# Shared FFN of tiles 3 to 22: low parts of the rows on GpSimd, transfers of gate weights spread over tiles 6 to 13

## The edit

The low parts of the rows of tiles 3 to 22 are computed by GpSimd with the same operation, no longer by DVE; those of tiles 0 to 2 and from 23 on stay on DVE. The 16 transfers of gate weights go out two at a time behind the low parts of tiles 6 to 13 instead of all at once when the weights are ready.

```diff
@@ GpSimd
-            pool.wait_ge(prob_ready, 1)
-            for b in range(B):
-                pool.dma_start(xn_rows[b * D:(b + 1) * D, L:].rearrange("(h j) e -> j h e", j=NH),
-                               sc_all[b * NH:(b + 1) * NH, :, :]).then_inc(prob_out, 16)
+            def b_rows_low(t, s):
+
+                pool.wait_ge(b_xT_sb, t + 1)
+                pool.tensor_tensor(xTs[:, s, 1, :, :].rearrange("p c n -> p (c n)"), xn[:, s, :],
+                                   xTs[:, s, 0, :, :].rearrange("p c n -> p (c n)").bitcast(F32),
+                                   ALU.subtract).then_inc(b_xT_lo, 1)
+
+            def gate_weights_out(part):
+
+                pool.wait_ge(prob_ready, 1)
+                for b in range(part * 2, part * 2 + 2):
+                    pool.dma_start(xn_rows[b * D:(b + 1) * D, L:].rearrange("(h j) e -> j h e", j=NH),
+                                   sc_all[b * NH:(b + 1) * NH, :, :]).then_inc(prob_out, 16)
+
+            pool.wait_ge(b_xT_lo, 3)
+            for t in range(3, NB + 1):
+                b_rows_low(t, t % 2)
+                if 6 <= t < 6 + B // 2:
+                    gate_weights_out(t - 6)
@@ VectorE, b_iteration
-                if not among(t, NT - 1):
-                    b_rows_low(t + 1, 1 - s)
@@ VectorE, after tile 21
             late_hidden(NB)
+            dve.wait_ge(b_xT_lo, NB + 1)
             b_rows_low(NB + 1, 1)
```

## What the kernel has to compute

```python
def reference(x, bias, ctx, k, gate_w, gate_up_proj, down_proj, sh_gate, sh_up, sh_down):
    # x: (16, 256, 512); ctx: (16, 256, 512); 64 experts, top 6, capacity 128, I = 192, SI = 384
    x = x + long_conv_attention(layernorm(x), k, bias, ctx, ctx, 8)   # stage A
    xf = layernorm(x).reshape(4096, 512)
    scores = softmax(xf @ gate_w.T); topk_w, topk_idx = top_k(scores, 6)
    # each expert takes its first 128 tokens: gx = xf[buf_tok]
    g, u = split(einsum('ech,ehi->eci', gx, gate_up_proj))
    routed = scatter_add(einsum('eci,eih->ech', silu(g) * u, down_proj) * buf_w)
    shared = silu(xf @ sh_gate.T) * (xf @ sh_up.T) @ sh_down.T
    return x + routed + shared
```

## Where the time went without the edit

| | before |
|---|---|
| time, median of 3 runs | 1164.33 us |
| the profiled execution: time, span | 1165.01 us, 1163.1 us |
| mean granted TensorE clock | 0.976 |
| PE busy | 1088.9 us (94%) |
| DVE busy | 840.0 us (72%) |
| ACT busy | 526.9 us (45%) |
| POOL busy | 709.4 us (61%) |

### One profiled run, no edit

One profiled execution on the slowest core, in us unless ns is written; L12 is line 12 of the kernel. 1 busy time (PEld: TensorE's weight loads), 2 busy tenths in 40 slices (PEclk: granted clock), 3 DMA queues, 4 the chain that ended last, 5 costly groups with the idle time before them and its releaser, 6 DMA issues. The chain is left out here.

```text
span 1163.1 us, 17622 instructions
## 1 busy us (share of the span) xinstructions
PE 1088.9 (94%) x5113; PEld 852.8 (73%) x5113; DVE 840.0 (72%) x1444; ACT 526.9 (45%) x958; POOL 709.4 (61%) x414
## 2 busy tenths in 40 slices
PE   3999999999999999999689999999999899999973
PEld 2778777877778777787578889777777667777642
DVE  3799999999999999998579994456556455565533
ACT  5565556555665556553412222444444344444421
POOL 6999999999999999993210000154444353443623
PEclk9999999999999999999889999999999989999986
DMA  6365554455445554452485444599999999999984
GB/s 181 104 186 159 166 142 139 145 158 166 130 134 157 164 150 135 141 150 73 123 222 160 122 115 120 179 286 279 289 290 294 284 234 286 276 282 291 291 210 52
DMA packets 92029, 217.08 MB, mean 187 GB/s; under 512 B 11239, under 2 KB 16167, under 8 KB 91856
## 3 DMA queue, kind: packets, MB, share of 16 engines
q1 hardware_dynamic: 75440, 177.75, 50.3%
q0 software_dynamic: 16544, 38.78, 15.9%
HBM read 164.82 MB, written 52.18 MB: 187 GB/s over the span
## 5 line engine op out<-in xcount | busy, mean ns | idle before, releaser
L1059 POOL TENSOR_TENSOR ring<-vT,pT 128x1024 f32<-128x1024 f32 x128 | 249.1, 1956 | 9.5 <-ACT vT L803 9.5
L445 PE MATMUL Y<-split,toep 128*128 128x512 f32 x576 | 238.4, 414 | 11.5 <-ACT toep L797 9.4
L1067 POOL TENSOR_TENSOR split<-ring,split 128x1024 fp32r<-128x1024 f32 x96 | 230.8, 2404 | 1.6 <-ACT split L809 1.6
L447 PE MATMUL Y<-split,toep 128*128 128x512 f32 x576 | 227.4, 395 | 0.0
L446 PE MATMUL Y<-split,toep 128*128 128x512 f32 x576 | 226.2, 393 | 0.0
L689 PE MATMUL Y<-ring,xT 128*128 128x384 f32 x512 | 193.1, 501 | 0.8 <-DMA ring<-in_L_ffn_down_proj_dram 0.8
L1221 DVE TENSOR_TENSOR z<-Y,cT 128x1024 f32<-128x1024 f32 x128 | 157.0, 1227 | 26.5 <-PE Y L449 25.4
L1106 POOL DMA_INDIRECT stage<-xn_rows,idx_i x64 | 75.7, 1183 | 161.9 <-issue 161.6
L1227 DVE TENSOR_REDUCE o<-z 128x128 f32<-128x1152 f32 x128 | 172.2, 1345 | 1.2
L445 PEld LDWEIGHTS Y<-split,toep 128*128 128x128 f32 x576 | 109.1, 189 | 31.6 <-issue 10.3
L809 ACT ACTIVATE split<-ring 128x1024 fp32r<-128x1024 f32 x96 | 100.8, 1050 | 57.9 <-POOL ring L1059 57.9
(11 more groups left out here) (167 smaller groups left out, 1905.1 us busy)
## 6 DMA issues: line engine op xcount, KB each, us to landing
ring<-_L_ffn_gate_up_proj_dram SPq DMA_DIRECT2D x64, 768.0 KB, 6.8
ring<-in_L_ffn_down_proj_dram SPq DMA_DIRECT2D x64, 384.0 KB, 8.9
gr<-filters SPq DMA_DIRECT2D x32, 512.0 KB, 4.0
stage<-in_x_dram SPq DMA_DIRECT2D x32, 256.0 KB, 5.4
pT<-in_turned_dram SPq DMA_DIRECT2D x32, 256.0 KB, 4.2
cT<-in_turned_dram SPq DMA_DIRECT2D x32, 256.0 KB, 4.2
xr<-in_x_dram SPq DMA_DIRECT2D x32, 256.0 KB, 3.7
xn_rows<-xn SPq DMA_DIRECT2D x32, 256.0 KB, 2.9
```

The costliest lines, as they stand in the source:

```text
L445: pe.matmul(y, high, kv[:, s, 0, a, n], start=(a == 0), stop=False)
L447: last = pe.matmul(y, low, kv[:, s, 0, a, n], start=False, stop=(a == c))
L1059: pool.tensor_tensor(to.rearrange("p (b j i) -> p b j i", i=NH, j=NH), a, d, ALU.mult).then_inc(kvp_ready, 1)
L1067: pool.tensor_tensor(kv[:, s, 1, c, :], kvp[c], kv[:, s, 0, c, :].bitcast(F32), ALU.subtract).then_inc(kv_ready, 1)
```

## On the chip

Change in run time: -0.67%.

| | before | after |
|---|---|---|
| time, median of 5 runs | 1164.36 us (1163.23 to 1167.55) | 1156.61 us (1155.79 to 1163.35) |
| ratio, with its 95% interval | | 0.9933 (0.9905 to 0.996) |
| the profiled execution: time, span | 1165.01, 1163.1 us | 1163.35, 1161.5 us |
| DVE busy, POOL busy | 840.0, 709.4 us | 828.7, 736.9 us |
| transposes of the hidden rows, tile 1 to tile 21 | 583.18 to 724.53: 141.35 us | 582.29 to 712.71: 130.42 us |

The kernel is 7.75 us faster by the medians; the interval of the ratio is a gain of 4.7 to 11.1 us. The profiled execution is the slowest of the five: their spans were 1161.5, 1154.2, 1154.0, 1154.7 and 1159.3 us. It can be read for the shared FFN, but its end is not typical.

A forecast was written before the change was run, and what follows sets the result against it. TensorE was taken to set the pace in the changed stretch, held up by DVE's queue. Gains of 3.8 + 7.0 = 10.8 us at most, 10 taken off 1164.3, gave 1154.5 us, 1151 to 1160 in 8 of 10 cases.

The forecast's parts named there:

- The sum: Shared FFN: 3.8 us from every second tile plus 7.0 us at tile 4, 10.8 us at most; 10 taken off.
- 7.0 us at tile 4: Tiles 3 to 5 took 20.20 us, 7.0 over need: late rows held DVE's queue, TensorE idled 4.33 us, then ran slow.
- 3.8 us in every second tile: Tiles 5 to 18: down matmuls wait about 0.6 us every second tile for the hidden low part, 3.8 us in all.
- Taking that out gives DVE the missing 0.6 us: Tiles 5 to 18: moving the 0.68 us row low part off DVE's full queue should recover most of 3.8 us.
- After the change the hidden low part no longer queues behind the late rows: Start of the shared FFN, tile 4: DVE's queue no longer stands at late rows, so the 7.0 us loss goes.
- The low part on GpSimd at about 1.2 us, free there: Added GpSimd subtraction per tile, about 1.2 us, starting right behind ACT; its result is needed some 5 us later.
- The strongest way to the other side: Transfers in tiles 6 to 13 delay row loads; four stalls at 7 us give about 1181 us; slower overall 0.04.
- Stage C begins with the same work and should just shift: Stage C would start earlier with unchanged work, so the forecast gain of 10 us would reach the kernel's end.

## Review

### Why the prediction was right, and which steps of it were not

**The main cause of the 7.75 us.** In the shared FFN, TensorE waited for the hidden low part, which stood in an engine's queue behind work on another tile's rows. The change took those waits away: tiles 1 to 21 went from 141.35 to 130.42 us, 10.9 less. It takes two things together: the row low parts out of the way of the hidden ones, and the rows of tile 4 on time, which the spread transfers give. With the low parts on GpSimd alone the tiles took 133.35 us, with the transfers spread alone 139.60, and only with both 130.4. GpSimd is not needed for it: with all low parts on DVE, but behind the hidden low part in its queue, and the transfers spread, they took 130.12 us, and the kernel 1158.13 us (0.9925, 0.9909 to 0.9942), the same as the change within the intervals, though its experts started 2.8 us later.

**The sum: 7.0 us at tile 4 and 3.8 us in every second tile, 10.8 together.** Right in size: the stage lost 10.9 us. A second profile of the same stage, in the kernel before without its shared adds, shows 140.00 us instead of 141.35, with a stall at tile 4 that is 1.3 us smaller, so about 1.3 us of the sum was this one execution's. Against the change without these adds (130.37 us) it is 9.6 us.

**"Taking that out gives DVE the missing 0.6 us": the waits went, but the reason given failed.** From tile 5 to 18 the change took 85.98 us instead of 89.70, as forecast. But DVE lacked no time. Its work for one tile is 6.58 us beside TensorE's 6.61: in the kernel with the changed order it did all of it and ran back to back at TensorE's pace. What cost 0.6 us in every second tile was the place of the row low part, ahead of the scan and the hidden low part. Putting it behind them, and nothing else, made those waits vanish, apart from one step that was 0.9 us longer. The Trainium skill, page "PSUM — Partial Sum Buffer", section "Engine vs sequencer instructions", says that "ScalarE/VectorE/GpSimdE queues are strict FIFO". The trace agrees: at tile 6 of the kernel with spread transfers alone DVE stood 1.90 us at the low part of late rows, with the scan and the hidden low part behind it.

**"After the change the hidden low part no longer queues behind the late rows" was half of it.** It named DVE's queue and passed over ACT's, which has the same order. With the row low parts off DVE's path and the rows still at 591.93 us, TensorE waited 1.9 us; with the order changed on DVE alone, 3.05 us, and there DVE waited 3.24 us for ACT. For this stall the rows themselves have to come earlier, and that was the work of the spread transfers: ACT has the rows of tile 4 at 586.27 to 587.25 us in the four kernels that have them, and at 591.68 to 592.71 in the four that issue them at once. Alone they did not help (0.9996): in the profile a stall came back at tile 6, beside the weight loads of the experts (4.1 us over a step's 6.6), and the waits in every second tile stayed.

**The low part on GpSimd at about 1.2 us, free there.** It took 1.28 to 1.30 us for all 20, and nobody waited for it. It was not quite free: one operation of DVE beside the last of them took 0.87 us instead of 0.27, at no cost to TensorE's step (7.1 us in every kernel).

**The strongest way to the other side, transfers in tiles 6 to 13 that make row loads late, about 1181 us.** It did not come about. From 590 us on ACT waited at most 5.0 us for the rows, and the longest step between two tiles up to tile 19 was 6.89 us. With the transfers spread and the low parts left on DVE it showed in small: DVE waited four times for late rows, 3.6 us in all, and three of the steps beside the transfers took 7.5 to 7.7 us.

**"Stage C begins with the same work and should just shift" missed in the profiled execution; for the median it stays open.** Ten microseconds were forecast, the shared FFN won 10.9 in the profiles, and the median fell by 7.75. The interval, 4.7 to 11.1 us, holds both figures, so the missing 2 to 3 us may be noise. In the profiles the experts started 11.2 us earlier, and that was whole up to expert 30. Behind it come two pauses in which five accumulating stores meet the experts' own accumulates and gathers on full DMA engines (a busy share of 1.05 before and 0.97 after, from 1090 to 1120 us); TensorE waited 3.47 us for a gather before and 9.62 after, in one execution each. The experts' stage, from expert 0 to 63, took 403.4 us before and 413.1 after, and 405 to 410 in the profiles of four more kernels with the stores. Without the stores it took 381.1 and 381.5 us: there the work did just shift, by 9.1 us at expert 0 and 8.8 at expert 63. So the pauses come with the stores, and they differ between profiles by more than the missing 3 us. Whether an earlier start makes them longer on average stays open.

### What to carry to other kernels

In an in-order queue, put what the bottleneck waits for ahead of what belongs to the next tile, above all ahead of anything that can wait for a load; look for it on each engine of the chain, as the second queue takes over the stall of the first. Look also at what the moved instruction now stands ahead of. An engine that is busy 97% of a stretch beside the one that sets the pace need not be short of time: count its work for one tile against the pace before moving work away, and try the order first. What is won ahead of a stage with saturated DMA and bunched stores should be counted with several microseconds of doubt.

### What the runs showed of the hardware

- While the 16 transfers of 64 KB in short pieces ran at once, issuing other transfers took longer. With the low parts alone moved, issuing a load of rows took SyncE 1.61 us and a load of the sum's rows 2.36, where the change shows 0.53 and 0.60. The rows of tile 4 came about 7 us after the issue of their load began (584.90 to 591.93), where it is 3.65 in the change (582.62 to 586.27). A late landing does not need these transfers, though: in the kernel with the transfers spread and the low parts on DVE the rows of tile 6 also took 7.0 us (596.58 to 603.61), ahead of the first of them (605.79), beside the weight loads.
- GpSimd's subtraction and DVE's scan ran side by side at no cost to either: the maximum took 2283 ns in the change and 2288 before. The Trainium skill, page "SBUF — State Buffer", section "SBUF: two separate sides", says that a DVE operation with two SBUF inputs and a GpSimd operation that reads SBUF block each other. The scan's maximum reads only one, so the trace agrees. It agrees in the other case too. The maximum that merges the two halves of the experts' lists reads both operands from SBUF, and it took 0.87 us in the change, ending 0.15 us behind the subtraction beside it, and 0.27 us in the kernel before. In the two other kernels with the low parts on GpSimd it took 0.89 and 0.68 us, again ending just behind a subtraction. First the change, then the kernel before:

```profile
706.22 1.29 POOL L1134 TENSOR_TENSOR split<-xn,split 128x512 fp32r<-128x512 f32 x1 [5.68 <-ACT split L903]
706.79 0.87 DVE L1397 TENSOR_TENSOR chosen<-w 64x128 f32<-64x128 f32 x1
...
718.60 0.27 DVE L1382 TENSOR_TENSOR chosen<-w 64x128 f32<-64x128 f32 x1
```

- A wait of TensorE of 4.3 us left the next matmuls slow, 4.18 us for nine (granted clock 0.50 from 596 to 601 us, the lower level of 1.2 GHz, where the change has 1.00, 2.4 GHz). One of 3.05 us did too, 3.80 us for nine, and one of 2.27, 3.28 us for nine; one of 1.88 us did not, 2.30 us for nine.
